# The last store of a field-product kernel, cut into 24 transfers

## What was changed

The last chunk leaves the loop and no longer counts among the 8 stores in flight. It is cut into eight column pieces of 400 fp32 (1,600 B a row). Each piece is stored by three transfers: rows 0 to 111, the next k rows, and the remaining 16 - k rows, with k = 8, 9, ..., 15. All 24 transfers count on one new semaphore, for which SyncE waits at the end.

```diff
+TAIL = [8, 9, 10, 11, 12, 13, 14, 15]
...
+        tail_stored = sem("tail_stored")
...
-                for c, (a, b) in enumerate(chunks):
+                for c, (a, b) in enumerate(chunks[:-1]):
...
-                for c in range(len(chunks) - IN_FLIGHT, len(chunks)):
+                a, b = chunks[-1]
+                slot = a % RING
+                sp.wait_ge(filled, pieces_until[b])
+                step = (b - a) * ROW // len(TAIL)
+                for i, k in enumerate(TAIL):
+                    for lo, hi in [(0, P - 16), (P - 16, P - 16 + k), (P - 16 + k, P)]:
+                        sp.dma_start(out_rows[lo:hi, a * ROW + i * step:a * ROW + (i + 1) * step],
+                                     ring[lo:hi, slot * ROW + i * step:slot * ROW + (i + 1) * step]
+                                     ).then_inc(tail_stored, 16)
+
+                for c in range(len(chunks) - 1 - IN_FLIGHT, len(chunks) - 1):
                     sp.wait_ge(stored[c % IN_FLIGHT], times_stored(c))
+                sp.wait_ge(tail_stored, 16 * 3 * len(TAIL))
```

## The program it belongs to

```python
proj = jnp.einsum('bfe,feg->bfg', x, bilinear_kernel)
out = proj[:, :, None, :] * x[:, None, :, :]
return out.reshape(B, field_size * field_size, embedding_size)
```

## The kernel as it stood

| what | value |
|---|---|
| median of 3 runs | 396.15 us |
| profiled execution, its own time | 396.05 us |
| profiled execution, span | 394.0 us |
| VectorE busy | 339.3 us (86%) |
| TensorE busy | 142.2 us (36%) |
| ScalarE busy | 30.1 us (8%) |
| DMA, mean over the span | 425 GB/s |
| HBM written | 163.84 MB |

### One profiled run, no edit

One profiled execution on the slowest core, in us unless ns is written; L12 is line 12 of the kernel. 1 busy time (PEld: TensorE's weight loads), 2 busy tenths in 40 slices (PEclk: granted clock), 3 DMA queues, 4 the chain that ended last, 5 costly groups with the idle time before them and its releaser, 6 DMA issues.

```text
span 394.0 us, 1569 instructions
## 1 busy us (share of the span) xinstructions
PE 142.2 (36%) x600; PEld 110.4 (28%) x600; DVE 339.3 (86%) x78; ACT 30.1 (8%) x52; POOL 0.7 (0%) x6
## 2 busy tenths in 40 slices
PE   5995443535253434434352524422522300000000
PEld 3873323324242423233242423322422300000000
DVE  3999999999999999999999999898988989893000
ACT  3121010100001010101010010100000000000000
POOL 0000000000000000000000000000000000000000
DMA  8999999999999999999999999999999999999995
GB/s 289 415 429 435 435 429 442 433 424 442 422 453 437 438 413 434 456 421 456 404 450 450 398 456 440 409 450 427 433 444 427 433 450 404 450 444 409 444 439 231
DMA packets 7398, 167.41 MB, mean 425 GB/s; under 512 B 2272, under 2 KB 2272, under 8 KB 3040
## 3 DMA queue, kind: packets, MB, share of 16 engines
q1 hardware_dynamic: 7248, 167.31, 98.9%
q10 hardware_dynamic: 144, 0.02, 0.0%
HBM read 3.48 MB, written 163.84 MB: 425 GB/s over the span
## 4 chain that ended last, share of the span: by engine, by line
DVE 48%; DMA 32%; issue 10%; PE 1%; SPq 0%; DVEq 0%
DVE ring L130 48%; DMA out_dram<-ring 31%; DMA x_sb<-in_r_inputs_dram 1%; PE proj_ps L177 1%; PE xT_ps L163 1%; SPq L97 0%; DVEq L125 0%; DVEq L122 0%
## 5 line engine op out<-in xcount | busy, mean ns | idle before, releaser
L130 DVE TENSOR_TENSOR ring<-x_sb,proj_ps 128x6400 f32<-128x6400 f32 (+3 forms) x78 | 339.3, 4422 | 20.0 <-DMA out_dram<-ring 13.4
L177 PE MATMUL proj_ps<-w_sb,xT 32*128 32x32 f32 x400 | 94.6, 396 | 168.7 <-DVE ring L130 168.7
L177 PEld LDWEIGHTS proj_ps<-w_sb,xT 32*128 32x128 f32 x400 | 88.9, 323 | 191.0 <-issue 190.6
L163 PE MATMUL xT_ps<-ident,x_sb 128*32 128x128 f32 x200 | 51.7, 414 | 4.4 <-DMA x_sb<-in_r_inputs_dram 4.4
L148 ACT COPY xT<-xT_ps 32x512 f32<-32x512 f32 (+2 forms) x51 | 28.8, 566 | 270.1 <-PE xT_ps L163 270.1
L163 PEld LDWEIGHTS xT_ps<-ident,x_sb 128*32 128x32 f32 x200 | 21.5, 128 | 13.8 <-issue 4.4
L148 ACT ACT_TABLE_LOAD x1 | 1.3, 1283 | 1.2 <-PEq L204 1.2
L109 POOL TENSOR_SCALAR_AFFINE_SELECT ident<-ident 128x128 f32<-128x128 f32 x1 | 0.3, 292 | 0.2 <-POOL ident L107 0.2
L107 POOL MEMSET ident<- 128x128 f32 x1 | 0.2, 204 | 0.3 <-POOLq L204 0.3
L204 POOL MEMSET const-bfloat16-1.0<- 128x1 bf16 x1 | 0.1, 101 | 0.0
L204 POOL MEMSET const-uint8-127<- 128x1 uint8 x1 | 0.1, 101 | 0.0
## 6 DMA issues: line engine op xcount, KB each, us to landing
out_dram<-ring SPq DMA_DIRECT2D x13, 7200.0 KB, 35.6
out_dram<-ring SPq DMA_DIRECT2D x3, 4000.0 KB, 16.9
out_dram<-ring SPq DMA_DIRECT2D x2, 5600.0 KB, 20.7
out_dram<-ring SPq DMA_DIRECT2D x6, 1600.0 KB, 10.3
out_dram<-ring SPq DMA_DIRECT2D x4, 2400.0 KB, 12.3
out_dram<-ring SPq DMA_DIRECT2D x3, 3200.0 KB, 14.1
out_dram<-ring SPq DMA_DIRECT2D x1, 6400.0 KB, 23.0
out_dram<-ring SPq DMA_DIRECT2D x1, 4800.0 KB, 18.1
```

Of the source, the lines that this page charges most:

```text
L130: nc.vector.tensor_tensor(out=ring[:, slot * ROW:(slot + fields) * ROW].rearrange("p (i j e) -> p i j e", i=fields, e=E), in0=x_sb[:, x_co ...
L163: last = nc.tensor.transpose(xT_ps[:, half + i * P:half + (i + 1) * P], x_sb[:, (a + i) * E:(a + i + 1) * E], ident[:, :])
L177: last = nc.tensor.matmul(proj_ps[:, bank + i * E:bank + (i + 1) * E], xT[:, half + i * P:half + (i + 1) * P], w_sb[:, f * E:(f + 1) * E], ...
```

## Measured

The edit cost 1.2% of the run time.

The changed kernel takes 400.79 us (median; 400.39 to 401.43 in 4 runs). The kernel before, run beside it, takes 396.01 us. The ratio is 1.0117, with a 95% interval of 1.0105 to 1.0128: it is slower by 4.8 us. The profiled execution took 401.12 us and its span is 399.0 us, 5.0 us longer than the span before.

What follows compares the result with a forecast made beforehand. The prediction took the store queue, not computing, to bound the end. Row shifts and small-packet costs, weighed over a late high or low engine, gave +0.3 us: 396.4 us, between 395.5 and 398.0.

Steps and rivals of the forecast that it cites:

- the store queue bounds the end: At the kernel's end: the last product ends near 359.3 us, then stores alone; SyncE waits 33.7 us for the last.
- 23 more issues cost nothing: On SyncE, last store: pieces are queued some 30 us before their bytes can move, so the added issues are free.
- a transfer of k rows uses the k lowest engines: Last store: one row per engine; engine 0 gets 72 rows, engine 15 gets 56, moving the extremes 0.48 us each way.
- the case with a low engine: Last store: if a low engine is late, it gets 87 more packets and 8 more rows, +0.5 to +2 us.
- small packets: Last store: 1,024 rows and 24 completions cost at most 18 ns a packet; engine 15's 55 more cost 0 to +1.0 us.
- the sum: At the end of the stores: row shift plus packet cost on the late engine, low and high weighed to +0.3 us.
- a high engine: Last store: if engine 15 is late, fewer rows against 55 more packets give -0.5 to +0.5 us.

## Review

### Why the prediction was wrong

The main cause: cutting the last store by rows. Two transfers of 112 and 16 rows in place of one of 128, with nothing else changed, cost 2.0 us (398.06 us); in eight column pieces they cost 3.9 us (400.01 us) where eight pieces of 128 rows cost 1.4 us (397.46 us). In the changed kernel the last two packets of 57,600 B of the DMA engine that finishes last took 3.26 and 3.97 us, where every such packet took 2.13 us in the kernel before: 3.0 us lost. The reading that fits all runs is that the row split changes which DMA engine reads which SBUF partition, so that engines that reach the last store early read from partitions that the latest engine is still storing from. What the others did meanwhile doesn't relieve it, since its own rows of the last store still come afterwards, 4.6 us. With the same cut in eight column pieces of 112 and 16 rows and the input in HBM as the source, its last two packets took 2.3 us and the kernel 397.99 us. Its two packets lost 0.4 us then. So most of the 3.0 us is lost where SBUF is read, and the HBM writes or the number of transfers don't explain it. The traces don't name a packet's partition, so that the two engines read the very same ones is an inference.

The rest of the 4.9 us by which that engine's last row came later in the profiled executions: 0.8 us for its own rows (68 of 1,600 B in 4.61 us, before 8 of 12,800 B in 3.82 us), 0.6 us for an instruction packet of 8,192 B that fell among its stores and slowed the packet behind it, and 0.5 us that were there before the first changed instruction.

Point by point:

- The prediction said that the store queue bounds the end, and not compute. Right: VectorE's and TensorE's busy times are unchanged. VectorE ends 0.5 us later, which is not the change's, and all other time is lost in the stores behind it.
- It said that 23 more issues cost nothing, since SyncE has 30 us. The reason failed, the conclusion largely holds: SyncE did not get them out in 30 us. Single issues took up to 7.0 us, and the last ended at 393.5 us. But the latest engine had rows without a gap to 397.9 us, and with two issues of at most 0.63 us the row split still cost 2.0 us. One cost does go with many issues: the instruction packet among the stores, 0.6 us on the latest engine, came in all four kernels with 8 or more issues and in none with one or two. That the stalled issues cost exactly nothing wasn't tried.
- It said that a transfer of k rows uses the k lowest engines and that engine 0 gets 72 rows and engine 15 gets 56, and could not tell which is late. The completions in the trace agree: 240 more packets, not 368. The latest engine's packets fit the fifth engine, with 68 rows, so the case with a low engine held, and its price of +0.5 to +2 us did too for what it counted: +0.8 us. The split into k and 16 - k rows is a small term: without it the kernel was 0.8 us faster by the medians, with intervals that just overlap, and 0.3 us by the latest engine's rows.
- It priced small packets at up to 18 ns each, 0 to 1.0 us on the late engine. Sized about right for what it meant: 64 rows of 1,600 B took 4.42 us, 69 ns each, in place of 3.82 us, +0.6 us. The kernel with eight pieces of 128 rows took 1.4 us more than before; the instruction packet is the other 0.6 us on its latest engine.
- The step that failed is the sum. It counted how many more rows and packets the late engine gets in the last store and left the packets of the store before it at their old duration, without a reason. It had no term for engines that read where another is still storing from. This term is 3.0 us on the latest engine, about three fifths of the 4.9 us; the forecast of +0.3 us had been weighed from extra rows and packets alone, -0.5 to +0.5 us for a high engine and +0.5 to +2 us for a low one.
- It also asked only whether the late engine is a high or a low one. By the runs it matters more that one engine is late at all: it was already 1.8 us behind the third latest in the kernel before (389.22 us against 387.38), so the others had time to read beside it.

### What to carry to other kernels

Before a store is cut by rows, ask which DMA engine reads which partitions in the transfers around it, and whether some engine is late; a cut by columns over all 128 rows keeps the assignment and was 2.5 us cheaper here in the same eight pieces. A count of bytes for each engine is not enough: look at the duration of the neighbours' packets. When DMA share stays high and GB/s falls in the same stretch (0.87 and 314 against 0.95 and 406), packets have become longer, and their durations tell which. Follow the engine that ends last through its packets before a loss is added up: the longest packet here, 4.10 us, was not on it.

### What the runs showed of the hardware

- Where the last store was cut by rows, packets of the store before it took up to 2.2 times as long: 3.97, 4.03 and 4.69 us for 57,600 B in place of 2.13 us. Rows of 12,800 B took up to 2.13 us in place of 0.48 us with 64 and 64 rows. After 385 us it was 2.34 us at most with HBM as the source of the last store, and 2.19 us without a row split. That the engines read the same part of SBUF is the inference from these runs.
- Behind many queued small rows single issues on SyncE were long: 4.6 to 14.2 us, where most stores of the kernel before took 0.33 us to issue. Of eight transfers of 128 rows of 1,600 B the eighth was long, of 24 shorter ones the 17th to 19th.
- Rows of 1,600 B took the latest engine 67 to 70 ns each, completions included (4.27 us for 64, 4.61 us for 68), where a row of 12,800 B took 479 ns, 60 ns for each 1,600 B.
- One engine was late for a reason outside of the kernel's stores. In the kernel before, 32 packets of 57,600 B between 169 and 315 us took 2.15 to 2.20 us in place of 2.13 us, 1.3 us too much in all, and all of them lie on the engine that ended last, 1.8 us behind the third latest. Why this engine is the slower one is open.
- An instruction packet of 8,192 B took 0.31 us on the engine that ended last, and the store packet behind it 2.39 to 2.42 us in place of 2.13 us, in each of the four kernels with 8 or more issues of the last store.
